# The three parts of an input array, each stored as one block in device memory

**Trace summary.** The page is one execution under the profiler, slowest core; times in us unless marked ns, Lnnn a source line. Parts: engine busy times, 40 slices in busy tenths (PEclk is TensorE's granted clock), DMA queues, the critical chain, the costliest instruction groups (busy, mean ns, idle before and its releaser), DMA issues.

```text
span 91.5 us, 1836 instructions; the slowest of 8 cores (90.9 to 91.5 us)
## 1 busy us (share of the span) xinstructions
PE 84.4 (92%) x711; PEld 72.5 (79%) x711; DVE 52.0 (57%) x129; ACT 35.6 (39%) x91; POOL 25.0 (27%) x68
## 2 busy tenths in 40 slices
PE   4999799877999999999999999989899999999980
PEld 4999679667679766556879899886899997999960
DVE  4394476854578942999969725368484364600040
ACT  1300002880286159113444780626729224362200
POOL 5997063069800008950030002002100021000000
PEclk9999999999999999999999999999999999999999
DMA  1999999934765367600000000000000000020002
GB/s 30 296 193 282 277 287 236 220 103 110 172 143 137 84 154 170 143 0 7 0 0 0 7 4 0 7 0 0 0 0 0 7 0 0 0 86 0 0 0 102
DMA packets 3736, 7.46 MB, mean 81 GB/s; under 512 B 992, under 2 KB 1680, under 8 KB 3728
## 3 DMA queue, kind: packets, MB, share of 16 engines
q1 hardware_dynamic: 3312, 7.12, 30.5%
q10 hardware_dynamic: 416, 0.23, 1.0%
HBM read 4.02 MB, written 0.43 MB: 49 GB/s over the span
## 4 chain that ended last, share of the span: by engine, by line
PE 60%; DMA 12%; DVE 11%; ACT 6%; SPq 4%; issue 2%; POOL 1%; DVEq 0%; ACTq 0%
DMA raw<-w_all 12%; PE banks L1013 10%; PE banks L999 9%; PE banks L942 7%; PE banks L929 5%; PE banks L870 4%; PE banks L872 3%; PE banks L871 3%; PE banks L963 3%; PE banks L854 3%; PE banks L899 3%; DVE nb L645 3%; PE banks L912 2%; PE banks L820 2%; ACT v L450 2%
## 5 line engine op out<-in xcount | busy, mean ns | idle before, releaser
L626 DVE TENSOR_REDUCE bounds<-banks 91x8 f32<-91x512 f32 (+1 forms) x18 | 11.5, 679 | 3.8 <-PE banks L872 3.7
L680 DVE TENSOR_TENSOR h<-banks,h 128x384 f32<-128x384 f32 (+2 forms) x7 | 2.9, 440 | 11.2 <-PE banks L1013 8.8
L999 PE MATMUL banks<-qk_hi,up_hi 128*128 128x256 f32 (+1 forms) x36 | 8.9, 320 | 0.0
L793 PE MATMUL banks<-qk_lo 128*128 128x256 f32 x40 | 7.7, 361 | 1.3 <-DVE qk_lo L702 1.3
L327 POOL TENSOR_TENSOR var_eps<-bn_mv,ln_eps 128x1 f32<-128x1 f32 (+2 forms) x6 | 1.4, 227 | 25.7 <-DVE bn_mv L577 25.6
L793 PEld LDWEIGHTS banks<-qk_lo 128*128 128x128 f32 x40 | 7.1, 262 | 1.3 <-DVE qk_lo L702 1.3
L870 PE MATMUL banks<-proj_hi,qk_hi 128*91 128x512 f32 (+1 forms) x18 | 7.3, 404 | 0.1
L872 PE MATMUL banks<-proj_hi,qk_lo 128*91 128x512 f32 (+1 forms) x18 | 7.1, 393 | 0.0
L871 PE MATMUL banks<-proj_lo,qk_hi 128*91 128x512 f32 (+1 forms) x18 | 7.1, 392 | 0.0
L942 PEld LDWEIGHTS banks<-context,qp 128*68 128x68 f32 x96 | 6.3, 142 | 0.9 <-issue 0.8
L942 PE MATMUL banks<-context,qp 128*68 128x34 f32 x96 | 6.3, 227 | 0.5 <-ACT context L473 0.5
(11 more groups left out here) (115 smaller groups left out, 190.8 us busy)
## 6 DMA issues: line engine op xcount, KB each, us to landing
stack<-qk_hi SPq DMA_DIRECT2D x16, 102.0 KB, 2.2
front<-front_x SPq DMA_DIRECT2D x3, 320.0 KB, 5.7
stack<-qk_lo SPq DMA_DIRECT2D x8, 102.0 KB, 2.2
w_sb<-w SPq DMA_DIRECT2D x1, 576.0 KB, 9.1
second<-x_second SPq DMA_DIRECT2D x1, 384.0 KB, 10.3
raw<-w_all SPq DMA_DIRECT2D x1, 384.0 KB, 11.4
raw<-w_all SPq DMA_DIRECT2D x2, 192.0 KB, 9.8
raw<-w_t SPq DMA_DIRECT2D x1, 384.0 KB, 7.8
```

What stands on the lines that cost most here:

```text
L626: nc.vector.tensor_reduce(bounds[g][0:rows, t].rearrange("p (s h) -> p s h", s=2)[:, :, heads], banks[0:rows, dash_bank(g, n)].rearrange(" ...
L793: nc.tensor.matmul(banks[:, 7, 0:2 * P], warm[:, 0:P], warm, start=True, stop=True)
L999: last = nc.tensor.matmul(banks[:, UP_BANKS[g][c % ahead], 0:FFN_TOKENS[g]], wt, x, start=(n == 0), stop=(n == 4))
```

**Old kernel.**

| | before |
|---|---|
| time, median of 3 | 94.03 us (93.93 to 94.10) |
| the profiled execution's own time | 93.47 us |
| its span, slowest core | 91.5 us (all cores 90.9 to 91.5) |
| granted TensorE clock | 1.000 |
| TensorE busy | 84.4 us (92%) |
| VectorE busy | 52.0 us (57%) |
| ScalarE busy | 35.6 us (39%) |
| GpSimd busy | 25.0 us (27%) |
| chain that ended last | PE 60%, DMA 12%, DVE 11%, ACT 6% of the span |
| DMA packets | 3736, 7.46 MB |

**Computes.**

```python
h = einsum('bnd,de->bne', patches(x), W) + b        # 36 patches of 768 values -> 192
h = concatenate([h, txt], axis=1)                   # (64, 68, 192)
h = h + attention(layernorm(h), Wq, Wk, Wv, Wo, proj)
h = h + ffn(layernorm(h), in_weight, in_bias, out_weight)
```

**Patch.** The host stores the array with the part as its outermost axis: (3, 128, 640) in place of (128, 3, 640). A load then reads 128 pieces of 2,560 bytes that lie directly behind each other, where before each piece began 7,680 bytes behind the last. The place in the on-chip memory, the order of the loads, their sizes and their semaphores stay as they were. The rearranging is done on the host and is not timed.

```diff
             for k in range(PARTS):
-                sp.dma_start(front[:, k], front_x[:, k]).then_inc(front_in[k], 16)
+                sp.dma_start(front[:, k], front_x[k]).then_inc(front_in[k], 16)
             sp.dma_start(rest[:], rest_x).then_inc(rest_in, 16)
             sp.dma_start(second[:], x_second).then_inc(x1_in, 16)
             sp.dma_start(w0_raw, w_all[0:P, :]).then_inc(w0_in, 16)
...
     images = main[:, :, :, 0].reshape(CORES, P, PARTS, PART_C * P)
-    front_x = [np.concatenate([tok_w, images[c]], axis=-1) for c in range(CORES)]
+    front_x = [np.concatenate([tok_w, images[c]], axis=-1).transpose(1, 0, 2) for c in range(CORES)]
```

**After the run.** Change in run time: -0.48%.

| | before | after |
|---|---|---|
| time, median of 21 runs each | 94.18 us | 93.81 us |
| ratio, 95% interval | | 0.9952 (0.9929 to 0.9976) |
| profiled execution's own time | 93.47 us | 93.88 us |
| its span, mean of the 8 cores | 91.1 us | 90.8 us |

A forecast was written before the change was run, and what follows sets the result against it. The prediction took the loads to bound the first 16 us, with the chain of waits on the second attention weight. From 94.03 us it took off 0.07 us to reach 93.96, said as 94.0 us, range 93.4 to 94.5 us.

The forecast's parts named there:

- What bounds the kernel: First 16 us: bound by loads, waits on the second attention weight until 16.03 us, then weight splits, value products at 21.09 us.
- No byte and no packet less: Front array loads: the change removes no byte, and with 2,560 bytes still going to each partition, no fewer packets were expected.
- How much earlier the weights land: Attention weights queued behind the front array: at most 0.73 us earlier, with 0.07 us taken for the likeliest case.
- a tenth of that, 0.07 us: Term for the likeliest case: a tenth of the 0.73 us off the weights' landing, inside the spread of the times before.
- the likeliest case: Whole kernel time within 0.2% of before, chance 0.45; faster by over 0.2% had 0.32.
- The bound of 0.73 us: Weights' landing: gain if the stride caused the whole dip, 2.6 x (1 - 206/287) = 0.73 us, giving 93.3 us.
- The argument against the stride: Stretches while front parts land, 275, 206 and 287 GB/s: the best is just as strided, so stride isn't shown to slow engines.
- Nearly all of it would come off the end: After the weights land, splits and products follow in series, so nearly all of the 0.73 us would shorten the kernel.
- The way to the other side: Front loads: neighbouring pieces contend for the same memory, weights 1.18 us later, 95.2 us; slower by over 0.2% had chance 0.23.

**Why the kernel became faster, and where the prediction missed.**

**The main cause.** Before the change the pieces of 2,560 bytes that one load of the first input array reads were 7,680 bytes apart, and with that distance the last of the 16 shares of a load come late, from the array's second load on. The loads queued behind end late too, up to the attention weights, on which the kernel waits until about 16 us. With the pieces side by side the last share of the array's third part came at 8.62 instead of 9.27 us (mean of 8 cores), the weights landed at 14.98 instead of 15.65 us, the products that use them began at 20.26 instead of 20.71 us, and the kernel took 0.45 us less (ratio 0.9952, 0.9929 to 0.9976). With the 7,680 bytes put back, but the three parts still in separate regions, the weights landed at 16.23 us and the time was that of before (1.0002, 0.9971 to 1.0032). With 5,120, 15,360 and 30,720 bytes the kernel was again faster than before (0.9875, 0.9936 and 0.9903). So it is shown that 7,680 bytes costs the time, and not gaps as such; that the late shares carry the cost is read from one trace of each kernel. Why 7,680 bytes is worse than 2,560, 5,120, 15,360 and 30,720 bytes is not shown.

**What bounds the kernel: right.** The prediction had the chain of waits go over the second attention weight, the splitting of the weights and the value products, and earlier embedding arrays worth nothing by themselves. In the kernel before, all 8 cores have that chain. A load of 192 KB nobody needs, put between the embedding arrays and the weights of the changed kernel, left the embedding arrays earlier than before (rest array at 9.85 us, before 10.59) and made the kernel 0.55% slower than before (1.0024 to 1.0085).

**No byte and no packet less: right.** The pages of both profiles have 3736 packets and 7.46 MB.

**How much earlier the weights land: this is the step that failed.** The prediction bounded the gain at 0.73 us, took a tenth of that, 0.07 us, without a measured reason for the tenth, and so came to 94.0 us and "within 0.2%" as the likeliest case. The weights came 15.65 - 14.98 = 0.67 us earlier, not 0.07. The time of 93.81 us lies inside the range of 93.4 to 94.5, and its 0.5% outside the case thought likeliest. The bound of 0.73 us was near the truth by luck. It was taken from the dip in the core's total rate, 206 GB/s between stretches at 275 and 287, and that dip stayed, at 199 GB/s after the change on the same core. The argument against the stride, that the best stretch was just as strided, also rested on the total rate, and that rate can't show the cost: it went from 257 to 262 GB/s between 2.0 and 9.9 us, and with 30,720 bytes the mean of the cores, 242 GB/s, was below the 248 of before although the kernel was faster. Before the change the first share of the rest array landed at 7.60 us, well ahead of the last share of the third part at 9.27 us. So later loads are read while the last shares of earlier ones are missing, the sum stays high, and a load counts as landed only with its last share.

**"Nearly all of it would come off the end": too much.** Of 0.67 us at the weights, 0.45 reached the value products and about 0.45 the end. The remainder was given back where the weights stopped being last. In the changed kernel only 6 of 8 cores still wait for them; on cores 0 and 2 TensorE itself is last, and their value products begin 6.22 and 5.59 us after the weights landed, on the other six 5.06 to 5.10 us. The chain of waits of core 0 after the change (start us, us, what):

```profile
core 0 of [0, 1, 2, 3, 4, 5, 6, 7], span 90.9 us
...
8.85 1.43 PE banks L793 x12
10.28 4.88 PE banks L805 x28
15.16 0.17 PE banks L847
15.34 0.65 PE banks L820 x6
...
19.77 0.65 issue
20.42 0.66 PE banks L854 x5
```

L793 is the block of 12 warm-up matmuls between two parts, L805 the embedding products behind it, one after the other without a wait. From here earlier weights are worth nothing on this core; the warm-ups and the products have become the path. The third part had landed at 8.5 us and the rest array at 9.5, and the products that use them stand behind this block.

These are means of the cores, and the time is that of the slowest one. The cores lie further apart after the change: their weights landed at 14.14 to 16.26 us, before at 15.25 to 16.03. In this execution the latest core gained nothing.

**The way to the other side: not seen in this change.** The prediction's strongest rival, that pieces side by side contend for the same part of memory and the kernel takes 95.2 us, did not come. The Trainium skill, DMA: Bandwidth & Descriptors, section "Latency and other measured facts", row "HBM row pitch at large powers of two", reports rates that depend on the distance from row to row, halving at 4 MiB and restored by 4 KiB more, and calls a clash of streams that advance together an inference. The runs here agree that the distance matters and that more bytes of distance can help (30,720 against 7,680 bytes: 0.9903 against 1.0002), but here the last shares moved and the rate hardly did (242 against 248 GB/s). No run here shows megabyte distances, and none shows that mechanism at 7,680 bytes.

**Still open:** what it is about 7,680 bytes that is slow, and whether the same engine is late each time; the trace doesn't say which engine moved a packet. In a larger array the same distance was worse (1.0148, 1.0099 to 1.0197, against 1.0002), mostly on the odd cores, so place or size has a share too. The distances of 5,120 bytes and more in separate regions were all made by enlarging the array, which moves what lies behind it in device memory; all three kernels with 7,680 bytes were slow and the four with other distances faster, but place at an unchanged distance was varied only at 7,680 bytes.

**What to carry to other kernels.**

Judge a load by when its last share lands, not by the core's GB/s: the spread of its 16 semaphore steps shows late shares that the total rate hides. The distance between the pieces of a load is worth a test of a few values, as it costs one line on the host, and a block without gaps is a safe one here but not the only good one. When a load ahead of the critical one is freed by some amount, look at what TensorE has queued at that moment: warm-up matmuls that filled a wait are the first to become the path.

**What the hardware did that was not expected.**

The distance acts mainly on the tail. At 7,680 bytes in separate regions the first share of the third part came at 6.35 us and the last at 9.97 us; at 30,720 bytes at 6.97 and 8.78 us. It also reaches loads whose own layout didn't change: the text, issued by ScalarE, landed at 8.69 us before and at 7.70 us after the change. The first front part shows nothing of it, with 4.28 us before and 4.09 to 4.35 us at all other distances but 15,360 bytes (4.46).

Issuing takes longer too where the loads lag. The fourth issue behind the front array (L291) took SyncE 0.97 us before and 0.61 us after, in the mean of the cores, and 1.50 and 1.80 us in the two other kernels with 7,680 bytes. On core 7, in the large array, it took 2.80 us, and the load behind it was issued at 6.46 instead of 4.51 us. That is not the whole delay: the first attention weight was issued at 3.2 us before and after the change, and landed at 14.00 and 12.89 us.

Late weights can cost a second time, through the clock. On core 7 of the changed kernel's profile they landed at 16.26 us, the latest of its cores. The stretches of that core (us, then busy time of PE, PEld, DVE, ACT and POOL, TensorE clock, DMA share, GB/s):

```profile
core 7 of [0, 1, 2, 3, 4, 5, 6, 7], span 92.2 us
...
14.00:16.00 2.00, 2.00 (x13) 1.41 (x11) 0.84 (x2) 0.00 (x0) 0.05 (x1) 1.00 0.99 248
16.00:18.00 2.00, 0.47 (x2) 0.30 (x2) 1.13 (x3) 1.72 (x5) 0.00 (x0) 1.00 1.06 235
18.00:20.00 2.00, 1.77 (x10) 1.75 (x10) 1.10 (x4) 0.88 (x3) 0.64 (x2) 0.68 0.69 173
20.00:22.00 2.00, 1.89 (x10) 1.60 (x9) 1.37 (x4) 1.38 (x4) 2.00 (x10) 0.50 0.14 53
22.00:24.00 2.00, 2.00 (x18) 1.70 (x17) 0.41 (x1) 0.67 (x2) 1.81 (x12) 0.97 0.43 105
```

TensorE worked only 0.47 us between 16 and 18 us; after that its granted clock went to 0.50, the 1.2 GHz level, until about 22 us. This core ended at 92.2 us, where core 6, whose weights landed at 15.53 us, kept clock 1.000 and ended at 91.0 us. Of these 1.2 us, 0.74 were there when the value products began (21.33 against 20.59 us); how much of the rest is the clock's is not separated. Late weights alone don't bring it: with the 7,680 bytes put back, core 6 had them at 17.14 us, but TensorE worked 1.85 us of the same stretch, and its clock stayed at 1.00.
